# Mixture-of-experts MLP: blocks of 512 and 256 rows in a fixed mix, and expert weights computed beside the ranking

## The chip, the cores and the metric

One core of a Trainium2 chip runs the whole program. The metric is device time in microseconds, the median of a few runs; the profile is one further execution with its own time. The engines are TensorE (PE, matmuls; PEld its weight loads), VectorE (DVE), ScalarE (ACT), GpSimd (POOL) and SyncE (SP, which here only issues DMAs). Sixteen DMA engines move data between the chip's DRAM and its on-chip memory.

## The reference, cut to what matters

64 sequences of 64 tokens with 288 channels, 4096 tokens in all, pass through two transformer layers. Each layer is modulated by a condition vector (shift, scale and gate per sequence) and has attention and an MLP, both added to the residual stream `x`. Layer 0 has one MLP (288 to 1152 to 288, gelu). Layer 1 has four such MLPs, the experts, and each token goes to two of them:

```
gate_logits = xf @ w_gate                       # [tokens, 4]
topk_logits, topk_idx = top_k(gate_logits, 2)
gates = softmax(topk_logits)                    # two weights per token
cw = sum(one_hot(topk_idx, 4) * gates[..., None], axis=1)
hmid = gelu(xf @ w1[e] + b1[e]);  eo[e] = hmid @ w2[e] + b2[e]
x + g_mlp[:, None, :] * sum_e cw[:, e] * eo[e]
```

## The kernel before

The program is four blocks with a barrier of all engines between them: `attention(0)`, `mlp(0)`, `attention(1)`, `mlp(1)`. Every engine has its own instruction stream, written out in order, and semaphores connect them. Matmuls in the MLPs are done as pairs of a high and a low part (`hi`, `lo`), three products instead of one, so that float32 accuracy is kept.

**Attention.** Blocks of 256 tokens pass through a software pipeline of steps; each step does stage k of block s-k. In layer 1 the last stages also route: PE computes the four gate logits, which DVE copies into the first four columns of the token's row in `htok`; `rank(q)` on DVE finds for a group of 512 tokens (256 for the last two groups, nine groups in all, list `PLACED`) each token's two experts; `prefixes` on PE counts earlier tokens of each expert; `rows_of(q)` turns that into slot numbers `pos`; and POOL's `scatter(b)` sends each token's row, logits and token number in front, with an indirect DMA (4 per block of 256) to two slots in the DRAM table `rows1`. POOL waits in `landed()` until earlier scatters have arrived before it goes on to the next `rstd`, residual addition or copy. After the last group `block_table()` on DVE computes for each block of the second MLP its first slot and its expert.

**Second MLP.** Each expert's slots are worked in blocks of 512 (`MB`), four tiles of 128 rows. The number of blocks is fixed at 2*4096/512 + 3 = 19, which covers every way in which the tokens can be spread; a block that runs over its expert's tokens works on blank rows. For each block, whichever its expert, SP loads the 512 rows, then the expert's up weights (`load_slot_up`) and down weights (`load_slot_dn`), some 5.5 MB, into one of two slots; the up slot is free when PE has finished the up products of the block before the last, the down slot when its down products are finished and DVE has added the bias of it (`z_bias`). All of SP's DMAs go down one queue in the order of its stream.

PE walks chunks n = (block b, chunk m), m = 0 to 8: seven up matmuls of chunk n (`rows_up`, line 295), then the down products of chunk n-2 (`rows_down`, line 1723, three matmuls per tile of 128 rows), and at m = 4 to 6 the transposes of the next block's rows. ACT makes the gelu (line 1558), DVE splits it (lines 1655 and 1657). At m = 1 of the next block DVE adds the bias (`add_bias`, line 1598) into the buffer `y`, at m = 2 and 3 it multiplies with the token's expert weight and gate (`weigh`, line 1609), and POOL adds each tile to the DRAM table `total` by an indirect DMA that accumulates (line 1507). `add_bias(b)` waits until the additions of block b-1 have landed, as `y` is single.

The expert weight of a row is a softmax over its two logits. It is computed per block: `row_logits(b+1)` on DVE at m = 7, a power on POOL (line 1493), `row_weights(b+1)` on DVE at m = 8. POOL's order per block is: additions of b-1 and wait until they landed, gather of the gates of b (line 1499) and wait until they landed, power of b+1.

When the last additions have landed SP copies `total` to the output, four DMAs from DRAM to DRAM (line 1479).

Of the kernel before, what the change touches and what calls it, by code (L numbers as in the profile page):

```python
# [4 lines left out]
F32 = mybir.dt.float32  # L5
# [23 lines left out]

MB = 4 * P  # L30
MLP_BLOCKS = (TOKENS // MB, 2 * TOKENS // MB + EXPERTS - 1)
SLOT_BLOCKS = EXPERTS * TOKENS // MB + 1

# [39 lines left out]
def build(nc, x, cond, w_qkv, b_qkv, w_proj, b_proj, w_up, b_up, w_down, b_down, w_ada, b_ada,  # L73
          w_gate, out):
    ctx = ExitStack()
    with ctx:
# [47 lines left out]

        NBLK = MLP_BLOCKS[1]
        steps_of = sb("steps_of", [P, 7])
        jminus = sb("jminus", [P, NBLK, 3])
        jidx = sb("jidx", [P, NBLK])
        ecount = sb("ecount", [P, 3])
        etri = sb("etri", [P, 3, EXPERTS])  # L130
        more = sb("more", [P, EXPERTS, 7])
        nmore = sb("nmore", [P, EXPERTS])
        pre = sb("pre", [P, 3, EXPERTS])
        first = sb("first", [P, 3])
        firstj = sb("firstj", [P, 3])
        reached = sb("reached", [P, NBLK, 5])
        eidx = sb("eidx", [P, NBLK])
        base_of = beats[:, :, :, :].rearrange("p t i j -> p (t i j)")[:, 0:3 * NBLK].rearrange("p (j e) -> p j e", e=3)
# [3 lines left out]
        barred = sb("barred", [P, NBLK, EXPERTS])  # L142

        idx = [sb(f"idx{i}", [P, 4, 2], I32) for i in range(2)]
        own4 = sb("own4", [P, 4, EXPERTS])
        rest4 = sb("rest4", [P, 4, EXPERTS])
        pair = sb("pair", [P, 4, 2])
        pmax = sb("pmax", [P, 4])
        euler = sb("euler", [P, 4, 2])
        psum4 = sb("psum4", [P, 4])  # L150
# [82 lines left out]
        def wada(l, k, j, rows):  # L233
# [55 lines left out]
        lg_mm, lg_sb, route, chosen, px_mm, px_sb, pos_done, table_step, table_done = map(sem, (  # L289
            "lg_mm", "lg_sb", "route", "chosen", "px_mm", "px_sb", "pos_done", "table_step", "table_done"))  # L290
# [169 lines left out]
        def route_constants(pool):  # L460
# [11 lines left out]
            pool.memset(etri[:, :, :], 1.0).then_inc(route_const, 1)  # L472
            pool.memset(reached[:, :, 0:1], 1.0).then_inc(route_const, 1)
            pool.memset(reached[:, :, 4:5], 0.0).then_inc(route_const, 1)
            pool.memset(euler[:, :, :], 2.718281828459045).then_inc(route_const, 1)
            n = 6
# [3 lines left out]
            triangle(etri[:, :, :], [[1, 3], [-1, EXPERTS]], 0, 0)  # L480
            n += 3
            ramp(n, rank_of[:, :, :], [[1, 2], [1, EXPERTS]], 1 - EXPERTS)
            ramp(n + 1, region[:, :], [[TOKENS, EXPERTS]], 0)
            ramp(n + 2, steps_of[:, :], [[MB, 7]], MB)
            ramp(n + 3, jminus[:, :, :], [[1, NBLK], [-1, 3]], -1)
            ramp(n + 4, jidx[:, :], [[1, NBLK]], 0)
            ramp(n + 5, ecount[:, :], [[1, 3]], 1)
# [80 lines left out]
        def attention(l):  # L568
# [39 lines left out]
            with nc.Block() as block:  # L608
# [90 lines left out]
                def _(pool):  # L699
# [173 lines left out]
                def _(dve):  # L873
# [85 lines left out]
                    def rank(q):  # L959
# [14 lines left out]
                                               rank_of[:, :, :].unsqueeze(2).to_broadcast(pairs), ALU.is_equal))  # L974
                        link(dve.tensor_tensor(sel[i][:, 0:n, :], choice[i][:, 0, 0:n, :], choice[i][:, 1, 0:n, :], ALU.add))
# [3 lines left out]
                        else:  # L979
                            dve.tensor_copy(acc[i][:, :], accd[:, :]).then_inc(chosen, 1)  # L980

# [14 lines left out]
                    def block_table():  # L996
# [3 lines left out]
                        def link2(op):  # L1000
# [3 lines left out]
                        cnt = count_ps  # L1004
                        link2(dve.tensor_tensor(more[:, :, :], cnt.unsqueeze(2).to_broadcast([P, EXPERTS, 7]),
                                                steps_of[:, :].unsqueeze(1).to_broadcast([P, EXPERTS, 7]), ALU.is_gt))
                        link2(dve.tensor_reduce(out=nmore[:, :], in_=more[:, :, :], axis=AX.X, op=ALU.add))
                        link2(dve.tensor_tensor(pre[:, :, :], nmore[:, :].unsqueeze(1).to_broadcast([P, 3, EXPERTS]), etri[:, :, :], ALU.mult))
                        link2(dve.tensor_reduce(out=first[:, :], in_=pre[:, :, :], axis=AX.X, op=ALU.add))
                        link2(dve.tensor_tensor(reached[:, :, 1:4], jminus[:, :, :],  # L1010
                                                first[:, :].unsqueeze(1).to_broadcast([P, NBLK, 3]), ALU.is_ge))
                        link2(dve.tensor_tensor(firstj[:, :], first[:, :], ecount[:, :], ALU.add))
                        link2(dve.tensor_reduce(out=eidx[:, :], in_=reached[:, :, 1:4], axis=AX.X, op=ALU.add))
                        link2(dve.tensor_tensor(base_of[:, :, :], reached[:, :, 1:4],
                                                firstj[:, :].unsqueeze(1).to_broadcast([P, NBLK, 3]), ALU.mult))
                        link2(dve.tensor_reduce(out=kidx[:, :], in_=base_of[:, :, :], axis=AX.X, op=ALU.max))
                        link2(dve.tensor_tensor(kidx[:, :], jidx[:, :], kidx[:, :], ALU.subtract))
                        link2(dve.tensor_scalar(kidx[:, :], kidx[:, :], float(TOKENS // MB), float(MB), ALU.min, ALU.mult))
                        dve.scalar_tensor_tensor(out=table[:, 0, :], in0=eidx[:, :], scalar=float(TOKENS), in1=kidx[:, :],
                                                 op0=ALU.mult, op1=ALU.add).then_inc(table_done, 1)  # L1020
                        dve.tensor_copy(table[:, 1, :], eidx[:, :]).then_inc(table_done, 1)
                        link2(dve.tensor_tensor(onehot[:, :, :], reached[:, :, 0:4], reached[:, :, 1:5], ALU.subtract))
                        dve.tensor_scalar(barred[:, :, :], onehot[:, :, :], -3.0e38, None, ALU.mult).then_inc(table_done, 1)
# [15 lines left out]
                    def body(s):  # L1039
# [21 lines left out]
                        if q is not None:  # L1061
                            rows_of(q)
# [261 lines left out]
        idx_done, cw_in, pw_in, pw_done, cw_step, cw_done, g_in, add_done = map(sem, (  # L1324
            "idx_done", "cw_in", "pw_in", "pw_done", "cw_step", "cw_done", "g_in", "add_done"))
# [10 lines left out]
        def load_slot_dn(sp, i, e):  # L1336
            sp.dma_start(dn[i][:, :].bitcast(F32),
                         dn_d[bass.ds(e, 1), :, :].rearrange("o p n -> p (o n)")).then_inc(dnw_in[i], 16)

# [16 lines left out]
        def mlp(l):  # L1356
            nblk = MLP_BLOCKS[l]
            N = nblk * MCH

# [7 lines left out]
            with nc.Block() as block:  # L1367
                @block.sync
                def _(sp):
                    def load_rows(b, r0):  # L1370

                        i = b % 2
                        if l:
                            sp.dma_start(htok[:, 4 * i:4 * i + 4, 0:PAYLOAD],
                                         rows1[bass.ds(r0, MB), :].rearrange("(t p) c -> p t c", p=P)).then_inc(rows_in[l][i], 16)
# [78 lines left out]
                    else:  # L1454
# [4 lines left out]
                        sp.wait_ge(table_done, 3)  # L1459
                        for b in range(1, nblk):  # L1460
                            r0 = sp.value_load(table[0:1, 0, b:b + 1], min_val=0, max_val=(SLOT_BLOCKS - 1) * MB)
# [329 lines left out]
```

## Time and profile before

| | us |
|---|---|
| median of 3 runs (lowest, highest) | 1689.19 (1684.44, 1692.54) |
| the profiled execution's own time | 1691.01 |
| its span, first to last instruction | 1689.2 |
| PE busy, share of the span | 1561.0 (92%) |
| DVE, ACT, POOL busy | 1047.0, 692.5, 447.8 |

`attention(1)` ends and `mlp(1)` begins at about 1068 us. In the rows a line begins with its start, then its length, the engine, the kernel's line, the operation and what it writes and reads; in square brackets stands how long the engine was idle before it and what ended that. An entry of several instructions has their number behind an x. In the windows each engine's busy time is followed by its instructions, and the last three columns are PE's granted clock (1.00 is 2.4 GHz, 0.50 is 1.2 GHz), the mean busy share of the 16 DMA engines, and the GB/s that they moved.

### The profile page before, as it was taken

The numbers are of one execution on the slowest core, as the hardware profiler recorded it, in microseconds if no ns is written. First come the engines' busy times: TensorE is split into PE (matmuls) and PEld (weight loads), VectorE is DVE, ScalarE is ACT, GpSimd is POOL, SyncE is SP. The second block draws the span as 40 slices with busy tenths as digits, with TensorE's granted clock in tenths as the row PEclk, the third lists the DMA queues.
The fourth block names the chain that finished last, engine by engine and source line by source line (L and its number), as shares of the span: only waits on it lengthen the run. The fifth ranks groups of instructions, "written<-read, shape, count | busy, mean of one in ns | idle before, by whom it ended". The sixth has DMA issues, their size and how long they took to land. (4 is left out here: it accounts for less than half of the span.)

```text
span 1689.2 us, 37673 instructions
## 1 busy us (share of the span) xinstructions
PE 1561.0 (92%) x15114; PEld 1419.0 (84%) x15114; DVE 1047.0 (62%) x2526; ACT 692.5 (41%) x1639; POOL 447.8 (27%) x459
## 2 busy tenths in 40 slices
PE   7999999967999996999999996599999999999993
PEld 4799999956888895999999985488898888888992
DVE  4478787764776766677777764355555555555551
ACT  4466666643443433655555641222222222222220
POOL 1121111110110102012332325233434334434442
PEclk9999999988999997999999985699999999999996
DMA  7256677754566632133333345568778788777746
GB/s 241 40 153 172 176 192 201 188 152 131 193 208 218 219 124 71 44 86 100 114 90 100 101 150 172 213 188 270 234 250 259 204 260 255 231 232 240 247 114 144
DMA packets 134288, 294.62 MB, mean 174 GB/s; under 512 B 20689, under 2 KB 94521, under 8 KB 129122
## 3 DMA queue, kind: packets, MB, share of 16 engines
q1 hardware_dynamic: 116450, 260.15, 49.2%
q0 software_dynamic: 17664, 32.06, 8.7%
q8 instruction: 120, 1.97, 0.5%
q14 instruction: 54, 0.44, 0.1%
HBM read 218.11 MB, written 78.77 MB: 176 GB/s over the span
## 5 line engine op out<-in xcount | busy, mean ns | idle before, releaser
L295 PE MATMUL scores<-hs,up 128*128 128x512 f32 (+1 forms) x1701 | 440.8, 399 | 4.0 <-DVE hs L1575 4.0
L295 PEld LDWEIGHTS scores<-hs,up 128*128 128x128 f32 (+1 forms) x1701 | 309.8, 190 | 61.1 <-DVE hs L1575 5.0
L1558 ACT ACTIVATE gel<-scores,bup 128x512 f32<-128x512 f32 x171 | 117.8, 689 | 424.0 <-PE scores L295 424.0
L1655 DVE CAST gelu_hi<-gel 128x512 fp32r<-128x512 f32 x243 | 108.1, 445 | 286.7 <-ACT gel L1558 286.0
L295 PE MATMUL gemm<-hs,wqk 128*128 128x256 f32 (+1 forms) x1792 | 246.9, 290 | 5.5 <-ACT qkT L834 3.3
L295 PEld LDWEIGHTS gemm<-hs,wqk 128*128 128x128 f32 (+1 forms) x1792 | 226.4, 193 | 9.4 <-ACT qkT L834 4.5
L1723 PE MATMUL probT_ps<-dn,gelu_hi 128*128 128x288 f32 x972 | 207.7, 302 | 3.6 <-DVE y L1598 3.6
L1723 PE MATMUL gemm<-dn,gelu_hi 128*128 128x288 f32 x972 | 201.0, 295 | 0.0
L1723 PEld LDWEIGHTS probT_ps<-dn,gelu_hi 128*128 128x128 f32 x972 | 163.7, 189 | 19.6 <-issue 4.6
L1507 POOL DMA_INDIRECT total<-y,idx x76 | 128.1, 1686 | 173.2 <-DVE y L1609 156.4
L1657 DVE TENSOR_TENSOR gelu_lo<-gel,gelu_hi 128x512 fp32r<-128x512 f32 x243 | 168.8, 695 | 8.4
L1723 PEld LDWEIGHTS gemm<-dn,gelu_hi 128*128 128x128 f32 x972 | 156.0, 188 | 0.0
L900 DVE TENSOR_REDUCE rowmax<-scores 128x8 f32<-128x512 f32 x128 | 87.7, 685 | 105.4 <-PE scores L1143 102.4
L1723 PE MATMUL probT_ps<-dn,gelu_lo 128*128 128x288 f32 x486 | 143.4, 295 | 0.0
L1723 PE MATMUL gemm<-dn,gelu_lo 128*128 128x288 f32 x486 | 143.2, 295 | 0.0
L834 ACT ACTIVATE qkT<-gemm 128x256 f32<-128x256 f32 x256 | 92.0, 382 | 111.4 <-PE gemm L295 109.2
L751 POOL TENSOR_TENSOR X<-X,y 128x288 f32<-128x288 f32 x64 | 50.8, 811 | 312.5 <-DVE y L1073 312.1
L1143 PE MATMUL scores<-qkT,qkT 18*64 18x64 f32 x4096 | 111.9, 223 | 3.0 <-issue 2.5
L1143 PEld LDWEIGHTS scores<-qkT,qkT 18*64 18x64 f32 x4096 | 102.7, 132 | 10.7 <-issue 8.5
L1558 ACT ACTIVATE gel<-scores,bup_first 128x512 f32<-128x512 f32 x72 | 49.6, 689 | 143.6 <-PE scores L295 143.6
L712 POOL TENSOR_TENSOR rstd<-vareps,mhalf 128x2 f32<-128x2 f32 x64 | 45.9, 727 | 232.1 <-DVE vareps L919 155.4
L806 ACT ACTIVATE probT<-probT_ps 128x512 f32<-128x512 f32 x128 | 69.7, 594 | 88.6 <-PE probT_ps L1168 85.2
(182 smaller groups left out, 2481.2 us busy)
## 6 DMA issues: line engine op xcount, KB each, us to landing
dn<-dn_d SPq DMA_DIRECT2D x19, 2736.0 KB, 10.3
up<-up_d SPq DMA_DIRECT2D x19, 2304.0 KB, 9.3
rows<-blank SPq DMA_DIRECT2D x33, 588.0 KB, 9.0
moda_bc<-mod_a SPq DMA_DIRECT2D x64, 288.0 KB
modf_bc<-mod_f SPq DMA_DIRECT2D x64, 288.0 KB, 7.1
htok<-rows SPq DMA_DIRECT2D x19, 588.0 KB, 13.1
gate_bc<-gate_a SPq DMA_DIRECT2D x64, 144.0 KB
up_d<-up SPq DMA_DIRECT2D x8, 1152.0 KB, 5.6
```

The costliest lines, as they stand in the source:

```text
L295: mm = pe.matmul(dst, stationary(a, rows), moving(b, rows), start=(n == 0), stop=(n == len(PAIRS) - 1))
L712: pool.tensor_tensor(rstd[k][:, :], vareps[k][:, :], mhalf[:, :], ALU.pow).then_inc(ln_rstd[k], 1)
L751: pool.tensor_tensor(X[:, 2 * b + t, :], X[:, 2 * b + t, :], y[:, t, :], ALU.add).then_inc(x_attn, 1)
L806: act.activation(probT[t][:, c * 512:(c + 1) * 512], probT_ps[:, c * 512:(c + 1) * 512], ACT.Copy).then_inc(pt_sb, 1)
L834: act.activation(qkT[q][:, g, :], gemm[n % 2][:, 0:BLK], ACT.Copy).then_inc(qk_sb, 1)
L900: dve.tensor_reduce(out=rowmax[t][:, heads], in_=sc, axis=AX.X, op=ALU.max).then_inc(s_max, 1)
L1143: mm = pe.matmul(scores[half * SEQ:(half + 1) * SEQ, h * SEQ:(h + 1) * SEQ], qkT[Q_][rows, g, js], qkT[K_][rows, g, js], start=True, stop= ...
L1507: pool.indirect_dma_start(out=total, out_offset=bass.IndirectOffsetOnAxis(ap=idx[b % 2][:, t, 0:1], axis=0), in_=y[:, t, :], in_offset=Non ...
L1558: act.activation(gel[n % 3][:, :], up_ps[n % 2], ACT.Gelu_apprx_tanh, bias=bias[:, m:m + 1]).then_inc(gelu_sb[l], 1)
L1655: dve.tensor_copy(gelu_hi[n % 3][:, :], gel[n % 3][:, :]).then_inc(g_hi[l], 1)
L1657: dve.tensor_tensor(gelu_lo[n % 3][:, :], gel[n % 3][:, :], gelu_hi[n % 3][:, :].bitcast(F32), ALU.subtract).then_inc(g_lo[l], 1)
L1723: mm = pe.matmul(down_ps[t], a[n % 3][:, ts], w(i, m, m + 1), start=(m == 0 and q == 0), stop=(m == MCH - 1 and q == 2))
```

## The change

The second MLP's row blocks are no longer all alike. There are 22: block 0 has 256 rows, blocks 1 to 13 have 512, blocks 14 to 21 have 256 (`ENTRY`, `TILES_OF`). They cover 13*512 + 9*256 = 8960 rows instead of 19*512 = 9728. Each expert's region in `rows1` grows by 512 slots, so that four more blank stores of 588 KB are made during `attention(0)`. `block_table` deals out large blocks first and small ones for the rest; it grows from 15 to 28 operations.

The expert weights move into `attention(1)`. `rank(q)` gets four more operations, which give the gap between a token's two logits; POOL's new `odds_of(q)` makes the power of it at the top of the step in which the group is placed, behind `landed()`; DVE's new `weights_of(q)`, ahead of `rows_of(q)`, makes the four weights and writes them over the logits, so that they travel with the row. `scatter` waits for them. In the MLP what is left is a product with the expert's one-hot row and a sum.

In the MLP on POOL, gates are gathered one block earlier into two alternating buffers, without a wait behind them, and additions wait for the last block's only ahead of their own issue. Small blocks have their own buffer `ysmall`; `add_bias` waits for the additions of the last block of the same size. The bias and weighing of the last block go tile by tile.

The copy of `total` to the output is issued when all blocks but the last three (`LATE = 3`) are added, behind the last weight load in SP's stream. The last three blocks are added to the output itself; the first of them waits for the copy.

```diff
+LARGE, SMALLB = 13, 9
+STRIDE = TOKENS + MB
+SLOT_BLOCKS = EXPERTS * STRIDE // MB + 1
+NBLK = LARGE + SMALLB
+ENTRY = [LARGE] + list(range(LARGE)) + list(range(LARGE + 1, NBLK))
+TILES_OF = ([4] * (TOKENS // MB), [4 if e < LARGE else 2 for e in ENTRY])
+TILES_TO = tuple([sum(t[:b]) for b in range(len(t) + 1)] for t in TILES_OF)
+LATE = 3
...
                     def scatter(b):
                         pool.wait_ge(pos_done, group_of(b) + 1)
+                        pool.wait_ge(wt_done, group_of(b) + 1)
...
+                    def odds_of(q):
+                        n = 2 * PLACED[q][1]
+                        landed()
+                        pool.wait_ge(gap_done, q + 1)
+                        pool.tensor_tensor(odds[q % 2][:, 0:n], euler[:, 0:n], gap[q % 2][:, 0:n], ALU.pow).then_inc(odds_done, 1)
+
                     def body(s):
+                        if placed(s) is not None:
+                            odds_of(placed(s))
                         if s < NB + ST_PV:
                             for b in scattered(s, False):
                                 scatter(b)
...
+                        link(dve.tensor_tensor(second[:, 0:n, :], choice[i][:, 1, 0:n, :], lg, ALU.mult))
+                        link(dve.tensor_reduce(out=next_best[:, 0:n], in_=second[:, 0:n, :], axis=AX.X, op=ALU.add))
+                        link(dve.tensor_reduce(out=best[:, 0:n], in_=lg, axis=AX.X, op=ALU.max))
+                        dve.tensor_tensor(gap[i][:, 0:n], next_best[:, 0:n], best[:, 0:n], ALU.subtract).then_inc(gap_done, 1)
...
+                    def weights_of(q):
+                        dve.wait_ge(odds_done, q + 1)
+                        link(dve.tensor_scalar(denom[:, 0:n], odds[i][:, 0:n], 1.0, None, ALU.add))
+                        link(dve.reciprocal(share[:, 0, 0:n], denom[:, 0:n]))
+                        link(dve.tensor_tensor(share[:, 1, 0:n], odds[i][:, 0:n], share[:, 0, 0:n], ALU.mult))
+                        link(dve.tensor_tensor(shares[:, :, 0:n, :], choice[i][:, :, 0:n, :],
+                                               share[:, :, 0:n].unsqueeze(3).to_broadcast(pairs), ALU.mult))
+                        dve.tensor_tensor(htok[:, 2 * (b0 % 4):2 * (b0 % 4) + n, 0:EXPERTS], shares[:, 0, 0:n, :],
+                                          shares[:, 1, 0:n, :], ALU.add).then_inc(wt_done, 1)
...
+                            weights_of(q)
                             rows_of(q)
...
+            def sums(b, t):
+                return ysmall[:, t, :] if tiles[b] == 2 else y[:, t, :]
+            def same_sums(b):
+                return max([a + 1 for a in range(b) if tiles[a] == tiles[b]], default=0)
...
                             if b >= 2:
-                                sp.wait_ge(f2_mm[l], 4 * MCH * (b - 1))
-                                sp.wait_ge(z_bias[l], 4 * (b - 1))
+                                sp.wait_ge(f2_mm[l], MCH * to[b - 1])
+                                sp.wait_ge(z_bias[l], to[b - 1])
                             load_slot_dn(sp, b % 2, e)
-                        sp.wait_ge(add_done, 64 * nblk)
+                        sp.wait_ge(add_done, 16 * to[nblk - LATE])
                         for q in range(4):
                             rs = slice(q * TOKENS // 4, (q + 1) * TOKENS // 4)
                             sp.dma_start(out[rs, :], total[rs, :]).then_inc(out_done, 16)
                         sp.wait_ge(out_done, 64)
+                        sp.wait_ge(add_done, 16 * to[nblk])
...
-                        pool.wait_ge(g_in, 64 * (b + 1))
...
                     def add_rows(b):
-                        for t in range(4):
-                            pool.wait_ge(z_gate[l], 4 * b + t + 1)
...
-                        pool.wait_ge(add_done, 64 * (b + 1))
+                        late = b >= nblk - LATE
+                        ge(pool, add_done, 16 * to[b])
+                        if b == nblk - LATE:
+                            pool.wait_ge(out_done, 64)
+                        for t in range(tiles[b]):
+                            pool.wait_ge(z_gate[l], to[b] + t + 1)
+                            token = bass.IndirectOffsetOnAxis(ap=idx[b % 3][:, t, 0:1], axis=0)
+                            if late:
+                                pool.indirect_dma_start(
+                                    out=out, out_offset=token, in_=sums(b, t), in_offset=None, compute_op=ALU.add,
+                                    bounds_check=TOKENS - 1, oob_is_err=False).then_inc(add_done, 16)
...
-                    power(0)
+                    fetch_gates(0)
                     for b in range(nblk):
                         if b:
                             add_rows(b - 1)
-                        fetch_gates(b)
                         if b + 1 < nblk:
-                            power(b + 1)
+                            fetch_gates(b + 1)
...
                     def add_bias(b):
                         if l:
-                            ge(dve, add_done, 64 * b)
+                            ge(dve, add_done, 16 * to[same_sums(b)])
...
-                        if l and m == 8 and b + 1 < nblk:
                             row_weights(b + 1)
...
-                        for t in range(4):
+                        for t in range(tiles[b]):
                             ts = slice(t * P, (t + 1) * P)
-                            if m == 0:
-                                ge(pe, z_bias[l], 4 * (b - 1) + t + 1)
+                            if m == 0 and b:
+                                pe.wait_ge(z_bias[l], to[b - 1] + min(t + 1, tiles[b - 1]))
```

## Rows read from the trace of the kernel before

**Rows 1.** Windows: a stretch of attention(1) in its steady steps.

```profile
900.00:1000.00 100.00, 98.09 (x1519) 93.83 (x1519) 75.88 (x207) 55.72 (x154) 33.64 (x42) 1.00 0.36 109
```

**Rows 2.** Chain that ended last: the second MLP's blocks 1, 2 and 7.

```profile
1107.80 1.64 PE scores L295 x7
...
1111.02 1.62 PE scores L295 x7
...
1290.00 1.64 PE scores L295 x7
```

**Rows 3.** Waits of PE from 1100 to 1660: total us, times, longest.

```profile
PE probT_ps L1723 <- DVE y L1598: 3.6, 2, 3.1
```

**Rows 4.** Timeline of POOL: the end of attention(1).

```profile
1034.16 0.71 POOL L712 TENSOR_TENSOR rstd<-vareps,mhalf 128x2 f32<-128x2 f32 x1 [2.65 <-DVE vareps L919]
...
1038.94 0.96 POOL L720 DMA_INDIRECT rows<-htok,pos  x1 [0.31 <-issue]
1041.70 0.19 POOL L756 COPY htok<-ids 128x4 f32<-128x4 f32 x1 [1.80 <-DMA rows<-htok,pos]
1042.45 1.10 POOL L720 DMA_INDIRECT rows<-htok,pos  x1 [0.56 <-issue]
...
1061.59 0.96 POOL L720 DMA_INDIRECT rows<-htok,pos  x1 [0.30 <-issue]
```

**Rows 5.** Timeline: the start of the second MLP.

```profile
1068.23 2.80 SPq L1374 DMA_DIRECT2D htok<-rows  x2
...
1078.10 2.50 PE L295 MATMUL scores<-hs,up 128*128 128x512 f32 x5 [2.00 <-DVE hs L1575]
...
1079.30 1.67 POOL L1493 TENSOR_TENSOR pair<-euler,pair 128x8 f32<-128x8 f32 x1 [16.75 <-DVE pair L1636]
```

**Rows 6.** Timeline of DVE: two small linked operations of rows_of.

```profile
1036.09 0.19 DVE L991 TENSOR_TENSOR where<-choice,place 128x32 f32<-128x32 f32 x1
1036.31 0.19 DVE L993 TENSOR_REDUCE posf<-where 128x8 f32<-128x32 f32 x1
```

**Rows 7.** Timeline of PE: matmuls with 256 columns in attention(1).

```profile
939.11 1.91 PE L295 MATMUL gemm<-hs,wqk 128*128 128x256 f32 x14
940.85 0.38 PE L1122 MATMUL probT_ps<-ident,xh 128*128 128x128 f32 x2
```

**Rows 8.** Timeline of SP: the up weights' load for block 2.

```profile
1107.12 0.33 SPq L1330 DMA_DIRECT2D up<-up_d  x1
```

**Rows 9.** Windows: the DMA engines in block 1, the last additions, the output copy.

```profile
1110.00:1114.00 4.00, 4.00 (x27) 3.69 (x26) 1.68 (x4) 0.85 (x2) 0.00 (x0) 1.00 0.99 424
1108.00:1138.00 30.00, 30.00 (x184) 26.99 (x183) 16.13 (x40) 8.23 (x13) 10.88 (x8) 1.00 0.78 246
1663.00:1671.00 8.00, 0.00 (x0) 0.00 (x0) 0.00 (x0) 0.00 (x0) 5.41 (x4) 0.51 0.64 72
1673.00:1687.00 14.00, 0.00 (x0) 0.00 (x0) 0.00 (x0) 0.00 (x0) 0.00 (x0) 0.50 1.03 334
```

**Rows 10.** Windows: block 1 while the DMA engines have a backlog.

```profile
1108.00:1130.00 22.00, 22.00 (x134) 19.62 (x133) 11.60 (x26) 5.48 (x9) 6.73 (x4) 1.00 0.96 309
```

**Rows 11.** Timeline: the end of the program.

```profile
1660.14 0.29 PE L1723 MATMUL gemm<-dn,gelu_lo 128*128 128x288 f32 x1
...
1667.78 1.55 POOL L1507 DMA_INDIRECT total<-y,idx  x1 [0.30 <-issue]
1671.71 2.55 SPq L1479 DMA_DIRECT2D result<-total  x4
```

**Rows 12.** Windows: PE's granted clock after two gaps and after a start.

```profile
998.50:1001.00 2.50, 0.14 (x5) 0.14 (x6) 1.69 (x3) 0.00 (x0) 0.00 (x0) 1.00 0.13 45
1001.00:1014.50 13.50, 13.46 (x65) 12.30 (x62) 6.86 (x20) 4.31 (x12) 2.45 (x4) 0.50 0.60 209
1078.00:1082.50 4.50, 4.40 (x10) 3.47 (x11) 1.34 (x9) 0.69 (x1) 2.70 (x2) 0.50 1.04 291
1511.50:1514.00 2.50, 0.00 (x0) 0.00 (x0) 2.40 (x7) 0.58 (x1) 0.00 (x0) 1.00 0.66 151
```

More of the change, by code:

```diff
@@ L123, in build @@
         pos = sb("pos", [P, 2, TILES], I32)
[L125 to L127 removed]
+        steps_of = sb("steps_of", [P, 2, 8])
         jidx = sb("jidx", [P, NBLK])
[L129 to L135, printed above, removed]
+        etri = sb("etri", [P, EXPERTS, EXPERTS])
+        more = sb("more", [P, EXPERTS, 8])
+        nfull = sb("nfull", [P, EXPERTS])
+        pre = sb("pre", [P, EXPERTS, EXPERTS])
+        ends = sb("ends", [P, EXPERTS + 1])
+        nlarge = sb("nlarge", [P, EXPERTS])
+        left = sb("left", [P, EXPERTS])
+        nsmall = sb("nsmall", [P, EXPERTS])
+        sends = sb("sends", [P, EXPERTS])
+        bounds = sb("bounds", [P, NBLK, 3])
+        behind = sb("behind", [P, LARGE, EXPERTS])
+        nbehind = sb("nbehind", [P, LARGE])
+        unused = sb("unused", [P, SMALLB])
         reached = sb("reached", [P, NBLK, 5])
         eidx = sb("eidx", [P, NBLK])
[L138 removed]
         kidx = sb("kidx", [P, NBLK])
@@ L141, in build @@
         onehot = sb("onehot", [P, NBLK, EXPERTS])
-        barred = sb("barred", [P, NBLK, EXPERTS])
-        idx = [sb(f"idx{i}", [P, 4, 2], I32) for i in range(2)]
+        idx = [sb(f"idx{i}", [P, 4, 2], I32) for i in range(3)]
+        ysmall = sb("ysmall", [P, 2, D])
         own4 = sb("own4", [P, 4, EXPERTS])
[L146 to L150, printed above, removed]
+        second = sb("second", [P, 4, EXPERTS])
+        best = sb("best", [P, 4])
+        next_best = sb("next_best", [P, 4])
+        gap = [sb(f"gap{i}", [P, 4]) for i in range(2)]
+        odds = [sb(f"odds{i}", [P, 4]) for i in range(2)]
+        euler = sb("euler", [P, 4])
+        denom = sb("denom", [P, 4])
+        share = sb("share", [P, 2, 4])
+        shares = sb("shares", [P, 2, 4, EXPERTS])
         cw = [sb(f"cw{i}", [P, 4]) for i in range(2)]
@@ L1009, in block_table @@
[L1009 to L1012, printed above, removed]
+                        cnt, counts = count_ps, [P, EXPERTS, 8]
+                        large, small = slice(0, LARGE), slice(LARGE, NBLK)
@@ new lines, in block_table @@
+                        link2(dve.tensor_scalar(ends[:, 1:EXPERTS], ends[:, 1:EXPERTS], float(LARGE), None, ALU.min))
+                        link2(dve.tensor_tensor(nlarge[:, :], ends[:, 1:EXPERTS + 1], ends[:, 0:EXPERTS], ALU.subtract))
+                        link2(dve.scalar_tensor_tensor(out=left[:, :], in0=nlarge[:, :], scalar=-float(MB), in1=cnt,
+                                                       op0=ALU.mult, op1=ALU.add))
+                        link2(dve.tensor_tensor(more[:, :, :], left[:, :].unsqueeze(2).to_broadcast(counts),
+                                                steps_of[:, 1, :].unsqueeze(1).to_broadcast(counts), ALU.is_gt))
@@ new lines, in block_table @@
+                        link2(dve.tensor_reduce(out=nsmall[:, :], in_=more[:, :, :], axis=AX.X, op=ALU.add))
+                        link2(dve.tensor_scalar(nsmall[:, 0:1], nsmall[:, 0:1], 1.0, None, ALU.max))
+                        link2(dve.tensor_tensor(pre[:, :, :], nsmall[:, :].unsqueeze(1).to_broadcast([P, EXPERTS, EXPERTS]), etri[:, :, :], ALU.mult))
+                        link2(dve.tensor_reduce(out=sends[:, :], in_=pre[:, :, :], axis=AX.X, op=ALU.add))
+                        link2(dve.tensor_copy(bounds[:, large, :], ends[:, 1:EXPERTS].unsqueeze(1).to_broadcast([P, LARGE, 3])))
@@ L1595, in add_bias, with weigh @@
                         db = dn[b % 2][:, DB:DB + D].bitcast(F32) if l else dnraw[0][:, DB:DB + D]
-                        for t in range(4):
-                            dve.wait_ge(f2_mm[l], 4 * (MCH * b + MCH - 1) + t + 1)
-                            dve.tensor_tensor(y[:, t, :], down_ps[t], db, ALU.add).then_inc(z_bias[l], 1)
-                    def weigh(b, t0):
+                        for t in range(tiles[b]):
+                            dve.wait_ge(f2_mm[l], downs(MCH * b + MCH - 1) + t + 1)
+                            dve.tensor_tensor(sums(b, t) if l else y[:, t, :], down_ps[t], db, ALU.add).then_inc(z_bias[l], 1)
+                            if b == nblk - 1:
+                                weigh(b, (t,))
+                    def weigh(b, ts):
                         if l:
-                            dve.wait_ge(g_in, 64 * (b + 1))
+                            dve.wait_ge(g_in[b % 2], 16 * sum(tiles[b % 2:b + 1:2]))
                             dve.wait_ge(cw_done, b + 1)
@@ L1692, in rows_T @@
                             pe.wait_ge(m_lo[l], 3 * b + 1)
-                        for t in range(4):
+                        for t in range(tiles[b]):
                             row = htok[:, 4 * i + t, H0:]
```

191 lines of the change are left out of this document (98 added, 93 removed).

## The prediction

> **What bounds the kernel now.** I read the windows by stretch first, then the chain that ended last, then the timelines of the places where the change adds or removes a wait. In attention(1) PE is busy 98 of 100 us and DVE 76 [rows 1]: PE sets the pace and DVE has a quarter of its time free. In the second MLP the chain of waits is PE from chunk to chunk. Six blocks take 1290.00 - 1107.80 = 182.2 us, 30.37 each; a chunk takes 3.22, of which 1.64 are the seven up matmuls and so 1.58 the twelve down matmuls [rows 2]; nine chunks leave 1.4 of the 30.37 for twelve transposes. PE waits for DVE 3.6 us in all [rows 3]. So 18 blocks from 1107.7 to PE's end at 1660.4 are almost pure matmul time, and what the change saves there is matmul time, unless something else takes its place. After 1660.4 come 28.8 us without matmuls: the last additions, their landing, then the copy [rows 11].
>
> The rival for the bound is the DMA queue. Over one block's 30 us the DMA engines are busy 0.78, 23.4 us [rows 9]. These split as follows. The last four additions, alone, take 0.64 of 8 us, 5.1 [rows 9]. The stretch up to 1130 holds 0.96 * 22 = 21.1 [rows 10]; the gates come after it, so they are 23.4 - 21.1 = 2.3. Loading 512 rows (0.6 MB, the size of a blank store) at the copy's 334 GB/s is 1.8. What is left, 14.2, is a block's weights, and that is the part that doesn't shrink with the rows.
>
> **Small blocks on PE.** Fourteen matmuls of 256 columns take 1.74 us from start to start, 0.87 for seven [rows 7], against 1.64 at 512. Down matmuls halve, 0.79. A small block is 9 * (0.87 + 0.79) + 0.7 = 15.6. ACT and DVE have the same instructions at half the width; even at full width they fit (PE waits for them only 3.6 us in 18 blocks), so I add nothing.
>
> **Small blocks on the DMA engines.** 14.2 + (5.1 + 2.3 + 1.8)/2 = 18.8, more than 15.6. I take 18.8 as the period of a small block in a row of them. Its floor is PE's 15.6; above it is 21 (second rival). With S the start of block 14 on PE: the up load of block 15 goes out about when S comes (in block 1: issued at 1107.12, data from 1108 [rows 8, 9]), the down load after the bias of block 13. Weights 14.2, four tiles of additions 5.1 and gates 1.2 end at S + 0.4 + 20.5 = S + 20.9. PE wants the down weights after three ups and two downs, 4.2 into block 15. Block 14 takes 7.8 + 2 * 1.58 + 7 * 0.79 + 0.7 = 17.2, so at S + 21.4: no wait yet. From there each block needs 18.8 of DMA: the down weights of block 21 land at S + 20.9 + 6 * 18.8 - 2.6 = S + 131.1. The 2.6 are two tiles of additions of block 19, which wait for the copy. SP isn't held by the stall, as its waits belong to the block before.
>
> **The copy.** It stands in SP's queue behind the last down load, so it ends a copy's work later: 1.03 * 14 = 14.4 [rows 9], plus an estimated 0.5 until its semaphore: S + 146.0. Whether the engines take it behind the weights or mixed with them, this sum of work is the same. Only then may POOL add block 19: two issues, the second 1.9 after the first, landing 3.9 after that (1667.78 to 1671.71 [rows 11]): S + 151.8. `add_bias(20)` shares `ysmall` with it and stands on DVE at m = 1 of block 21; behind it queue every later gelu split and so PE. With the bias (0.5) PE goes on at S + 152.3, having nine downs and six ups left, 12.3. After such a gap the clock is at 1.2 GHz; at the MLP's start it stayed there for 4.5 us of matmuls [rows 12], which costs 2.25. PE ends at S + 166.9. Without the copy's wait it would end at S + 131.1 + 12.3 = S + 143.4: 23 us of the copy come back as a stall.
>
> **The tail.** Last bias and weighing 1.0, two issues, landing 3.9, and about 1.2 to the end of the span: 7.6 after PE, where before it was 28.8.
>
> **The end of attention(1).** POOL sets it: 16 scatters back to back, 1.27 apart, from 1042.45 to 1061.59, then 5.7 to the barrier's end and the first load [rows 4, 5]. The change puts a `landed()` and a power between blocks 12 and 13 and again between 14 and 15. Landing takes 2.76 from the last issue's start (1038.94 to 1041.70), the power 0.71 for two elements [rows 4]; with two gaps of 0.17 and less the usual 1.27 that is +2.5, twice. A small linked DVE operation is 0.22 [rows 6]: four more in `rank` shift everything by 0.9, and the last scatter also waits for `weights_of` and `rows_of`, nine operations, 2.0. Sum +7.9: the first load at 1076.1 instead of 1068.2. `block_table`, 28 * 0.22 = 6.2, runs beside the last four scatters (5.1) and the 5.7 behind them; if the barrier turns out not to be POOL's, up to 1.1 more.
>
> **The steady steps of attention(1).** Seven groups add 9 * 0.22 = 2.0 us of DVE each, and POOL's power (four elements, between 0.71 for two [rows 4] and 1.67 for eight [rows 5]) delays the scatter, the next `rstd` and `ln1` behind it. DVE's free quarter covers it [rows 1]. I take 0.5 for all; bounds 0 and 7 * 3 = 21, if all of it reaches PE. The blank stores, four more beside 33, are off the path: 0, at most some 3.
>
> **Block 0.** From the first load to the first up matmul it takes 9.9 [rows 5]; with half the rows I take two thirds, 6.7 (bounds 5 and 9.9). Then 9 * 0.87 + 7 * 0.79 + 1.4 + 2.25 for the slow clock = 17.0. Block 1 starts at 1076.1 + 6.7 + 17.0 = 1099.8, before 1107.7. Its weights, 16 to 20 us after the first load, are there.
>
> **Large blocks.** 13 * 30.37, less 1.6 (two small downs) and 0.7 (small transposes): 392.5, so S = 1492.3. POOL's and DVE's per-block chain through gates and power goes; its 3.6 us [rows 3] aren't in 30.37.
>
> **Sum.** 1492.3 + 166.9 + 7.6 + 0.5 = 1667.3 against the span's 1689.2: -21.9, 1.3%. From block 1 to PE's end it is 559 against 553: the 768 rows that are saved go to DMA waits and the copy, and the gain is the tail (-21) and block 0 (-15), less the end of attention (+8). The profiled execution's own time, 1691.0, is 1.8 above both its span and the runs' median, so the median forecast is 1667.
>
> **A rule of the skill against a row.** The trace shows 424 GB/s at a DMA share of 0.99 while weights alone are loaded [rows 9]. The Trainium skill, "DMA: Bandwidth & Descriptors", Specifications, gives about 358 GB/s as the limit of a core's HBM traffic; the measurement differs. By that figure 5.5 MB of weights would take an estimated 15.4 in place of 14.2, a small block 20.0, and the sum would be 1674.
>
> **Rivals.** *Loads keep up (0.12).* Small blocks run at PE's 15.6: down weights of block 21 at S + 111.9, the copy's stall as before, 1648. For it: weights at 424 GB/s. Against: additions, gates and rows in the same engines.
>
> *Loads are slower together (0.13).* While additions are in flight the mean is 309 GB/s [rows 10]; if a small block's 6.4 MB all go at that, its period is 21 and the time 1667 + 6 * 2.2 = 1680. For it: additions take 5.1 us for 0.6 MB. Against: a small block has half as many.
>
> *Attention pays (0.06).* POOL's power ahead of the scatter holds `rstd` in each of seven steps by 3 us: 1688, no change. Against: DVE's slack.
>
> *The clock falls in the small blocks (0.07), slower.* PE idles some 3 us in each. A gap of 2.5 us that ended at 1001 was followed by 13.5 us at 1.2 GHz; one of the same length from 1511.5 was spent at 2.4 GHz to its end [rows 12]. With h us at 1.2 GHz the period is 15.6 + h/2 where that exceeds 18.8. The gain is gone at 22.4, so from h = 13.6 on, just the row's 13.5; with the clock low throughout the period is 31, and the time 1738.
>
> **Chances and range.** Forecast 0.60 (1655 to 1678), the rivals as given, 0.02 for anything else. 0.5% (8.4 us) is about what a measurement can tell from no change, so faster means under 1680.7: 0.60 + 0.12 + half of 0.13: 0.78. Same: the other half, and attention: 0.13. Slower: the clock and the rest, 0.09. The range 1646 to 1686 leaves out the clock, most of the attention rival and the lowest part of the first.
>
> **What would show it.** Right: scatter groups of POOL at the end of attention with gaps of about 2.5 us more; a first MLP load near 1076; a DMA share near 1 and PE busy about 0.83 through blocks 15 to 20; PE idle for some 20 us in block 21, ended by `y` or `ysmall` after the copy; no copy after the last matmul. Wrong: small blocks at 15.6 or above 21 us, half clock in them, or longer steps in attention(1).

## The result and the profile after

The changed kernel takes 1667.4 us (median of 4 runs, 1666.7 to 1668.6) beside 1687.2 for the kernel before on the same chip: ratio 0.988, 95% interval 0.985 to 0.991. The forecast was 1667, with 1646 to 1686 around it. The profiled execution took 1667.3, its span 1665.6.

Busy times, and the DMA engines over 40 equal slices, from the page of the changed kernel:

```profile
PE 1525.2 (92%) x15123; PEld 1402.0 (84%) x15123; DVE 1033.3 (62%) x2547; ACT 693.6 (42%) x1678; POOL 399.1 (24%) x439
...
DMA  8256766685466752123434425296877868769993
GB/s 240 45 155 171 177 174 174 185 239 166 133 221 222 227 171 73 27 71 79 116 116 116 116 79 205 79 339 216 282 215 251 274 198 270 246 216 359 360 370 90
```

The last three slices with a 9 lie in the row of small blocks: the DMA engines are full there, as otherwise only in the slice where the second MLP starts. What PE waits for in it (total us, times, longest), and the windows of blocks 15 to 19:

```profile
PE probT_ps L1807 <- DVE ysmall L1702: 28.8, 7, 17.5
```

```profile
1515.00:1533.00 18.00, 14.77 (x120) 14.54 (x118) 8.57 (x26) 5.45 (x13) 5.49 (x4) 1.00 1.04 366
1533.00:1551.00 18.00, 16.93 (x123) 16.73 (x123) 9.35 (x28) 5.45 (x13) 5.18 (x4) 0.91 1.03 360
1551.00:1569.00 18.00, 15.49 (x123) 15.30 (x123) 9.50 (x29) 5.45 (x13) 5.17 (x4) 1.00 1.02 356
1569.00:1587.00 18.00, 16.99 (x123) 16.79 (x123) 9.69 (x28) 5.39 (x13) 5.17 (x4) 0.91 1.04 361
1587.00:1605.00 18.00, 15.49 (x123) 15.29 (x123) 9.46 (x28) 5.51 (x14) 5.19 (x4) 1.00 1.03 355
```

A block takes 18 us, in which PE works 15.5, or 17 where part of the block ran at 1.2 GHz, as here:

```profile
1571.00:1574.00 3.00, 3.00 (x15) 3.00 (x15) 1.29 (x3) 0.47 (x1) 2.04 (x2) 0.50 1.03 401
```

Before, PE waited only 3.6 us for `y` in all of this MLP [rows 3]. The chain of work that ended last says what a block's 18 us are made of (start, length, what):

```profile
1573.58 13.46 DMA total<-ysmall,idx
1590.02 1.65 issue
1591.68 13.45 DMA total<-ysmall,idx
1608.46 25.59 DMA result<-total
1635.30 1.54 issue
1636.85 3.94 DMA result<-ysmall,idx
...
1653.42 2.03 PE probT_ps L1807 x15
```

The bias of block b-1 stands on DVE until the additions of b-2 have left `ysmall`. They land 13.5 us after their second issue; from the bias to that issue it is 4.6 more (1568.96 to 1573.58), and the sum is 18.1. In block 21 the copy into `out` (`result` here) is ahead of the additions: it lands 25.6 us after its last issue, at 1634.05, and only then POOL adds block 19. The bias, on DVE's timeline:

```profile
1587.06 0.82 DVE L1702 TENSOR_TENSOR ysmall<-probT_ps,dn 128x288 f32<-128x288 f32 x2 [0.81 <-DMA total<-ysmall,idx]
1605.15 0.82 DVE L1702 TENSOR_TENSOR ysmall<-probT_ps,dn 128x288 f32<-128x288 f32 x2 [2.33 <-DMA total<-ysmall,idx]
1640.81 0.82 DVE L1702 TENSOR_TENSOR ysmall<-probT_ps,dn 128x288 f32<-128x288 f32 x2 [17.18 <-DMA result<-ysmall,idx]
```

The end of attention(1), POOL's timeline, answers to [rows 4]:

```profile
1037.30 0.70 POOL L737 TENSOR_TENSOR rstd<-vareps,mhalf 128x2 f32<-128x2 f32 x1 [0.70 <-DVE vareps L953]
...
1052.23 0.72 POOL L763 TENSOR_TENSOR odds<-euler,gap 128x2 f32<-128x2 f32 x1 [1.88 <-DMA rows<-htok,pos]
...
1065.05 0.72 POOL L763 TENSOR_TENSOR odds<-euler,gap 128x2 f32<-128x2 f32 x1 [2.02 <-issue]
1067.76 1.04 POOL L746 DMA_INDIRECT rows<-htok,pos  x1 [1.99 <-DVE pos L1047]
```

The two powers now stand between the scatters, each behind a wait of about 2 us, and the last group waits 2 us more for its positions. SP's first load of the second MLP comes 41.05 us after that `rstd`, where it was 34.07:

```profile
1078.35 2.74 SPq L1470 DMA_DIRECT2D htok<-rows  x2
```

### The profile page after: what moved, and what is told of

Same layout as the page of the kernel before. It is cut to its first block and busy times, and to the rows that moved or that the text cites. A ratio compares the mean times of both kernels' runs of the same rounds, so it can differ in the third digit from the quotient of the medians.

```text
span 1665.6 us, 37893 instructions
## 1 busy us (share of the span) xinstructions
PE 1525.2 (92%) x15123; PEld 1402.0 (84%) x15123; DVE 1033.3 (62%) x2547; ACT 693.6 (42%) x1678; POOL 399.1 (24%) x439
## 5 line engine op out<-in xcount | busy, mean ns | idle before, releaser
L318 PE MATMUL scores<-hs,up 128*128 128x512 f32 (+3 forms) x1890 | 426.0, 366 | 3.3 <-DVE hs L1679 3.3
L1744 DVE CAST gelu_hi<-gel 128x512 fp32r<-128x512 f32 (+1 forms) x270 | 108.7, 402 | 319.5 <-ACT gel L1662 308.0
L1662 ACT ACTIVATE gel<-scores,bup 128x512 f32<-128x512 f32 (+1 forms) x198 | 119.0, 601 | 413.7 <-PE scores L318 413.7
L1807 PE MATMUL probT_ps<-dn,gelu_hi 128*128 128x288 f32 x1080 | 233.3, 305 | 28.8 <-DVE ysmall L1702 28.8
L1746 DVE TENSOR_TENSOR gelu_lo<-gel,gelu_hi 128x512 fp32r<-128x512 f32 (+1 forms) x270 | 165.5, 613 | 9.3
L1807 PE MATMUL gemm<-dn,gelu_hi 128*128 128x288 f32 x756 | 156.2, 295 | 0.0
L1807 PEld LDWEIGHTS gemm<-dn,gelu_hi 128*128 128x128 f32 x756 | 121.0, 188 | 0.0
L1612 POOL DMA_INDIRECT total<-y,idx x52 | 82.2, 1581 | 125.9 <-DVE y L1715 114.0
L1807 PE MATMUL gemm<-dn,gelu_lo 128*128 128x288 f32 x378 | 111.3, 295 | 0.0
L1807 PEld LDWEIGHTS probT_ps<-dn,gelu_lo 128*128 128x128 f32 x540 | 103.1, 191 | 0.0
```

The costliest lines, as they stand in the source:

```text
L318: mm = pe.matmul(dst, stationary(a, rows), moving(b, rows), start=(n == 0), stop=(n == len(PAIRS) - 1))
L1612: pool.indirect_dma_start(out=total, out_offset=token, in_=sums(b, t), in_offset=None, compute_op=ALU.add).then_inc(add_done, 16)
L1662: act.activation(gel[n % 3][:, cols], up_ps[n % 2][:, cols], ACT.Gelu_apprx_tanh, bias=bias[:, m:m + 1]).then_inc(gelu_sb[l], 1)
L1744: dve.tensor_copy(gelu_hi[n % 3][:, cols], gel[n % 3][:, cols]).then_inc(g_hi[l], 1)
L1746: dve.tensor_tensor(gelu_lo[n % 3][:, cols], gel[n % 3][:, cols], gelu_hi[n % 3][:, cols].bitcast(F32), ALU.subtract).then_inc(g_lo[l], 1)
L1807: mm = pe.matmul(down_ps[t], a[n % 3][:, ts], w(i, m, m + 1), start=(m == 0 and q == 0), stop=(m == MCH - 1 and q == 2))
```

## The experiments

The theory after the result: a row of small blocks asks as much of the DMA engines as they give; the single tile `ysmall` is where the backlog reaches PE; the early copy comes back as a stall. The rivals: the chain through `ysmall` is slow by itself; the copy is worth its place; the new work at the end of attention(1) decides. Each result is given as a ratio to the kernel before on the same chip.

**Two tiles for the small sums.**

```
 ...
 def sums(b, t):
+    if tiles[b] == 2 and tiles[:b].count(2) % 2:
+        return moda_bc[:, 0, t * D:(t + 1) * D]
     return ysmall[:, t, :] if tiles[b] == 2 else y[:, t, :]
 def same_sums(b):
-    return max([a + 1 for a in range(b) if tiles[a] == tiles[b]], default=0)
+    same = [a + 1 for a in range(b) if tiles[a] == tiles[b]]
+    keep = 2 if tiles[b] == 2 else 1
+    return same[-keep] if len(same) >= keep else 0
```

> The sums of the small blocks alternate between `ysmall` and the tile of attention's modulation, which the second MLP doesn't use; so the bias of small block b waits for the additions of b - 2, no longer b - 1. Theory A (the DMA engines are full, share 1.03, and `ysmall` is only the place where the backlog shows): the period of blocks 15 to 20 stays at 18.0 us, within 0.5, and PE waits for down weights or up weights instead. The bias of block 20 no longer needs block 19's additions, so most of the copy's stall of 17 us passes behind the last matmul, where the additions of 20 and 21 follow those of 19: about 1656. Theory B (the chain bias, weighing, issue, landing 13.5 us later, bias is the limit by itself): the period falls to 16.0 or less, and the time to 1648 or less.

Measured: 1657.9, ratio 0.979 (0.975 to 0.984). PE's waits from block 14 on, and DVE's timeline of the bias of blocks 15, 16 and 20:

```profile
PE probT_ps L1811 <- DMA dn<-dn_d: 8.5, 5, 2.0
PE probT_ps L1811 <- DVE gelu_lo L1750: 1.3, 1, 1.3
PE probT_ps L1811 <- DVE moda_bc L1706: 0.2, 1, 0.2
```

```profile
1535.70 0.81 DVE L1706 TENSOR_TENSOR ysmall<-probT_ps,dn 128x288 f32<-128x288 f32 x2
...
1554.67 0.81 DVE L1706 TENSOR_TENSOR moda_bc<-probT_ps,dn 128x288 f32<-128x288 f32 x2
...
1622.84 0.81 DVE L1706 TENSOR_TENSOR moda_bc<-probT_ps,dn 128x288 f32<-128x288 f32 x2
```

The wait moves to the down weights, as theory A says, the copy's stall leaves the row, and the time is 2 us above the 1656 that A gave. A's period of 18.0 is missed: the four blocks from the bias of 16 to that of 20 take 68.2 us, 17.0 each. With the block before them, which took 19.0 at a granted clock of 0.91, five take 17.4 each. So the one tile had cost 0.6 to 1 us a block. Theory B's 16 is not reached.

**Fewer weights.**

```
-load_slot_dn(sp, b % 2, e)
+load_slot_dn(sp, b % 2, e, b > LARGE + 2)
 def load_slot_dn(sp, i, e, light=False):
+    c0 = DB if light else 0
+    sp.dma_start(dn[i][:, c0:]..., dn_d[bass.ds(e, 1), :, c0:]...)
 ...
```

> Blocks 16 to 21 load only the bias columns of the down weights (288 of 5,472), so their down products use what blocks 14 and 15 left in the two buffers; instructions, waits and additions are as before. Theory A (the additions of a small block take 13.5 us to land because the weights fill the same engines): landing falls to 4 to 7 us, the wait for `ysmall` goes, the period is PE's 15.6 to 16.2, the copy lands sooner because it has no weights ahead of it, and the time is 1632 to 1642. Theory B (additions of one small block take 13.5 us whatever else is loaded): landing and the period of 18.0 stay, and only the copy's stall gets shorter: 1655 to 1667.

This kernel leaves out the down weights of blocks 16 to 21, so its output is not the reference's; its time shows what their loads cost. Measured: 1652.8, 0.976 (0.971 to 0.981). The bias on DVE's timeline, and the landing of the `ysmall` additions from 1550 to 1605, first in the changed kernel, then here:

```profile
1557.01 0.81 DVE L1703 TENSOR_TENSOR ysmall<-probT_ps,dn 128x288 f32<-128x288 f32 x2
...
1603.99 0.81 DVE L1703 TENSOR_TENSOR ysmall<-probT_ps,dn 128x288 f32<-128x288 f32 x2
```

```profile
DMA to landing us min/median/max: 13.3/13.6/13.8
...
DMA to landing us min/median/max: 7.0/7.3/7.7
```

Three blocks in 46.98 us are 15.66 each, PE's floor, with one tile as before. Landing fell from 13.6 to 7.3 us, a little above theory A's 4 to 7: the weights make the additions slow. Theory A holds for the period. It missed the time by 11 us: the bias of block 15 still waited 8.1 us for block 14's additions, and the copy, behind the up weights of block 21, landed at 1627.0 and still held PE for 14.2.

**Straight into `out`.** The copy and the wait for it are gone too.

```
-sp.dma_start(total[b * BLK:(b + 1) * BLK, :]...
+sp.dma_start(out[b * BLK:(b + 1) * BLK, :]...
-late = b >= nblk - LATE
+late = True
 ...
```

> Attention(1) stores its rows into `out` instead of `total`, every addition goes into `out` with the bounds check, and the copy is gone. Theory A (the 17.5 us wait of PE in block 21 is the copy alone): the wait falls to the 1 to 2 us of the other small blocks, nothing else moves, and the time is 1649 to 1652. Rival (with the copy out of the way the down weights of block 21 or the additions of block 19 are late by themselves, or additions with a bounds check are slower in all 22 blocks): 1655 or more.

Measured: 1652.1 (1651.1 to 1652.7), 0.977 (0.973 to 0.981). PE's waits:

```profile
PE probT_ps L1800 <- DVE ysmall L1695: 17.3, 7, 7.5
```

In block 21 the bias waited 2.4 us in place of 17.2; the longest wait is now that of block 15's bias, which comes out between 3.4 and 8.5 us in the runs with one tile (what decides it is open). Theory A at its upper edge: the copy alone is the stall, and bounds checks cost nothing that shows.

**The copy last**, as before (`LATE = 0`).

> All additions go into `total`, and the copy follows the last of them, as in the kernel before; everything else is as changed. Theory A (the early copy comes back in full as a stall): PE's wait in block 21 falls by 16 us, the time behind the last matmul rises from 10 to 27 to 29, and the total is 1665 to 1670, no different from the changed kernel. Rival (the early copy is worth part of its 14 us): 1675 to 1685.

Measured: 1663.5 (1656.0 to 1670.7), 0.984 (0.978 to 0.989), an interval that overlaps the changed kernel's, and 1.5 us below theory A's range. PE's waits:

```profile
PE probT_ps L1807 <- DVE ysmall L1702: 10.7, 6, 4.0
PE probT_ps L1807 <- DMA dn<-dn_d: 2.7, 1, 2.7
```

The stall is gone (28.8 us of waits became 13.4) and comes back behind the last matmul: the last bias is at 1636.7, the end at 1661.7, 26 us after PE's end where A had 27 to 29. Putting the copy under the matmuls gained nothing.

**Control.** The changed kernel again, beside the next three.

> The changed kernel itself once more, beside the next three, as their control: 1663 to 1670. With the same code up to block 14, the runs so far put the first up load of block 1 between 1098.9 and 1107.8, so a single profiled execution says nothing about 3 us there; its steps (from POOL's last power of `rstd` to the first load, from the first load to block 1) should repeat within 1 us.

Measured: 1670.5 (1662.6 to 1675.9), 0.989 (0.986 to 0.992), 0.5 us above the expected range. From the last `rstd` to the first load it took 41.0 us, as in the first profile. That `rstd` itself comes anywhere from 1035.6 to 1044.6 in six kernels with the same code up to there.

**Odds without the wait.**

```
 def odds_of(q):
     n = 2 * PLACED[q][1]
-    landed()
     pool.wait_ge(gap_done, q + 1)
```

> The power of the odds no longer waits until the scattered rows have landed; the last two scatters' `landed()` for `rstd` and the additions stay. Theory A (each of the two waits at the end of attention(1) costs about 2.5 us on POOL's path): from the last `rstd` to the first load 36 instead of 41 us, and the time 5 us below the control. Rival (POOL then stands at the same place for gap, weights or positions from DVE, or at its next `landed()`): 39 to 41 us, and no difference from the control.

Measured: 1663.6 (1654.5 to 1671.1), 0.985 (0.983 to 0.988); the interval overlaps the control's. POOL's timeline:

```profile
1051.75 0.74 POOL L762 TENSOR_TENSOR odds<-euler,gap 128x2 f32<-128x2 f32 x1
...
1062.58 0.72 POOL L762 TENSOR_TENSOR odds<-euler,gap 128x2 f32<-128x2 f32 x1
1065.30 1.04 POOL L746 DMA_INDIRECT rows<-htok,pos  x1 [2.00 <-DVE pos L1046]
```

From `rstd` to the first load 37.1 us, 3.9 less than the control: the two waits are real, at 1.9 each. The 2.5 of theory A was the prediction's price for a wait together with its power of 0.7; the powers and the 2 us for positions stay.

**Another order of the blocks.**

```
-ENTRY = [LARGE] + list(range(LARGE)) + list(range(LARGE + 1, NBLK))
+PAIR = SMALLB - 1
+ENTRY = [LARGE] + list(range(LARGE - PAIR)) + [e for k in range(PAIR)
+                   for e in (LARGE - PAIR + k, LARGE + 1 + k)]
```

> Only the order of the blocks changes: block 0, five large ones, then eight pairs of a large and a small one; the copy still comes with the last three blocks late. Theory A (a row of small blocks asks more of the DMA engines, 17 to 18 us a block, than PE's 15.6, while a large one leaves them some 7 us of 30.4 free): PE waits nowhere in the pairs, a pair takes 46 us, additions land within the next block, the copy runs beside the last large block, and the time is 1630 to 1638. Rival (additions and weights of a small block crowd the engines in any order, or the additions of the large block before are late for the next): pairs of 48 us or more, 1645 or more.

Measured: 1634.2 (1630.5 to 1637.0), 0.968 (0.966 to 0.970). Six pairs, in one window:

```profile
1305.00:1580.00 275.00, 274.90 (x1841) 254.79 (x1839) 151.96 (x363) 83.60 (x156) 94.47 (x72) 1.00 0.91 305
```

PE is busy 274.9 of 275 us; the DMA engines have a tenth left, and PE's clock stays at 2.4 GHz. From the bias of one small block to that of the sixth after it, a pair takes 45.7:

```profile
1305.38 0.82 DVE L1703 TENSOR_TENSOR ysmall<-probT_ps,dn 128x288 f32<-128x288 f32 x2
...
1579.59 0.81 DVE L1703 TENSOR_TENSOR ysmall<-probT_ps,dn 128x288 f32<-128x288 f32 x2
```

The same instructions and the same bytes as in the control, 36 us less: the order was the cost, the row's periods and the copy's stall together.

**The winners together**: this order, `out`, and the odds without the wait.

> The alternating order, all additions straight into `out` without a copy, and the power of the odds without its wait: the parts that cost most, together. If the three are independent, and the alternating order has already hidden the copy, it is the time of the alternating order alone less 5 us for the odds and 0 to 3 for the copy: 1625 to 1632. Rival (the copy's traffic still costs something in the alternating order, or additions into `out` with a bounds check cost more): outside that.

Measured: 1628.4 (1619.2 to 1635.6), 0.9645 (0.961 to 0.968), the lowest median of the study, in an interval that overlaps the alternating order's alone. From the last bias to the end of the span it takes 8.8 us (1617.89 to 1626.7), in the alternating order with its copy 11.7 (1620.46 to 1632.2): the hidden copy still delayed the last additions by 3.

**The weights part alone**: 19 blocks of 512 rows, the table of before, `LATE = 0`.

> One part of the change alone: the expert weights are computed with the ranking and sent with the rows, and gates and index tiles have the new buffers, but the second MLP keeps 19 blocks of 512 rows and copies at the end. Theory A (this part costs 7 us at the end of attention(1) and gives back PE's 3.6 us of waits for the weighed sums): 3 us above the kernel before, so 1688 to 1696 where that stands at 1689, no difference; the whole gain of the change is then the small blocks'. Rival (the power, the softmax and the gates that go out of the second MLP had held up more than PE's wait shows, at its start above all): 1682 or less.

Measured: 1694.9, ratio 1.0039 (1.0019 to 1.0059): 6 us slower, where theory A had 3 and no difference that shows. The last `rstd` and SP's first load:

```profile
1036.61 0.69 POOL L731 TENSOR_TENSOR rstd<-vareps,mhalf 128x2 f32<-128x2 f32 x1 [0.69 <-DVE vareps L947]
...
1077.14 2.76 SPq L1440 DMA_DIRECT2D htok<-rows  x2
```

That is 40.5 us (+6.5). PE no longer waits for `y`, and the 18 blocks took 4.1 us less. In this profile the `rstd` itself is 2.5 us later than before; this kernel has the four further blank stores too (below). Sending the weights with the rows doesn't pay for itself here. Beside the kernel with the copy last (0.984) the small blocks are worth 2.0%, some 34 us.

**A row with two tiles and no copy** (the first and the third experiment together).

> Small blocks still in a row, but with two sum tiles and all additions into `out`: neither the one tile nor the copy can hold PE. Theory A (with both gone the row is limited by its loads, 17.0 us a block as with two tiles alone): the wait is for down weights, the period 17.0, and the time 1640 to 1648, some 7 us below the additions into `out` alone and 10 above the alternating order. Rival (without the copy's and the late additions' traffic the loads keep up): the period 15.7, 1634 or less.

Measured: 1644.4 (1639.0 to 1645.5), 0.972 (0.968 to 0.976): the time that theory A gave, but not its period. PE's waits, and a window of the row:

```profile
PE probT_ps L1804 <- DMA dn<-dn_d: 7.2, 5, 2.5
```

```profile
1547.00:1567.00 20.00, 17.52 (x130) 17.31 (x130) 9.99 (x31) 5.44 (x13) 5.18 (x4) 0.91 1.03 351
```

The wait is for down weights, but the period is 18.2 (bias from 1530.22 to 1621.05 in five blocks), not 17.0. The granted clock was 0.90 or 0.91 in three of these five blocks, which took 19.1 to 19.4; the other two, at 1.00, took 17.3 and 15.8. In the first experiment it fell in one of five, which took 19.0 beside 17.0. So the longer period goes with more blocks in which the clock fell. Whether the slow clock makes the block longer, or the longer waits here (up to 2.5 us, there 2.0) bring the slow clock, is open; the two also ran on different chips.

## Why the prediction was right, and where not

- **End of attention(1).** Forecast +7.0 from the last `rstd` to the first load; measured 41.05 - 34.07 = +6.98, and +6.5 with the weights part alone. The parts fit too: a wait with its power makes the gap between two scatters 2.5 to 2.6 longer, and the wait for positions is 2.0. The first load came at 1078.35 and not 1076.1; these 2.2 us lie ahead of that `rstd` (blank stores, below).
- **Block 0 and the large blocks.** Block 0 was to take 23.7 us from the first load and took 23.2 (PE's first matmuls of block 1 at 1101.55). The 13 large blocks were to take 392.5 and took 391.7, so S is 1493.2 against 1492.3. (The second line of [rows 2] is block 1's second chunk, as the prediction reads it, not block 2.)
- **Blank stores.** I put the four further ones at 0, at most 3. They stand at the end of attention(0), ahead of loads of `modf_bc` in SP's stream (347.31 and 362.37; before, the last went out at 326.16), and DVE waits for these loads, once before and three times after (total us, times, longest, from 345 to 395):

```profile
DVE htok L942 <- DMA modf_bc<-mod_f: 3.7, 1, 3.7
...
DVE htok L976 <- DMA modf_bc<-mod_f: 6.9, 3, 2.4
```

  From the third-last `rstd` of attention(0) to the last it takes 25.2 us in place of 22.0, and 24.8 to 26.6 in the other ten traces with these stores. So the term was some 3 us; no run takes the stores out alone.
- **Small blocks.** Forecast 18.8 us, measured 18.1: right kind, size 4% too large. The step that was wrong is what arrives last. I had the down weights; it is the additions. I priced their landing at the 3.9 us of an empty queue, the only one in the rows, and didn't carry the full engines over to them: 13.5. The trace of before had one among loads: the last addition of a block went out at 1124.58, and POOL went on when it had landed, 6.9 us later:

```profile
1124.58 1.55 POOL L1507 DMA_INDIRECT total<-y,idx  x1 [0.30 <-issue]
1131.46 1.02 POOL L1499 DMA_INDIRECT gate_bc<-gate_f,idx  x1 [5.32 <-DMA total<-y,idx]
```

  The sum of DMA work was too large as well: half the additions, the gates and the rows were to add 4.6 to 14.2 of weights; with two tiles, where PE waits for loads, a block takes 17.0 to 18.2, so they add 2.8 to 4.0.
- **The copy.** S + 146.0 forecast, S + 140.8 measured (1634.05). The down weights of block 21 landed at S + 128.3 (15.3 after their issue at 1606.18) where I had 131.1, and the copy 12.5 behind them where I had 14.9. PE goes on at S + 148.2 (forecast 152.3) and takes 14.0 us to its end where I had 14.6, the slow clock included. That the early copy comes back as a stall was right: PE stood 17.5 us where I had 23. That it then gains nothing was already in the forecast's terms, which I didn't add up: without the stall PE ends at S + 143.4, and with the tail of before, 28.8, that is S + 172.2, against S + 174.5. With the copy last the time is no worse.
- **Tail.** 7.6 forecast (with the issues 1.9 apart its terms make 8.0), 10.1 measured (1655.45 to 1665.6): last bias and weighing take turns, 2.0 in place of 1.0; the last issue, at 1659.41, lands after 2.7 in place of 3.9, and from there to the end it is 3.5 in place of 1.2.
- **Sum.** +0.9 at S, -4.7 at PE's end, +2.5 in the tail and -0.5 for the steady steps, which showed nothing clear of the scatter: 1.8 below the 1667.3 that the terms gave for the span. The forecast took that for the median too, and the profiled execution's time is 1.7 above its span, so the median of 1667.4 comes nearer than the terms do. Errors of both signs; the closeness is partly luck.
- **Rivals.** Loads that keep up with PE's 15.6: no, 18.1. Loads at 309 GB/s together: no, 359 while full. The clock: a wait of 2.4 us (bias at 1568.96) was followed by a block in which PE worked 1.5 us longer, 3 us at 1.2 GHz, in every other block. In this kernel it is hidden under the period (18.1 with it, 17.9 and 18.1 without), far from the 13.6 that I gave as its break-even. Attention's steady steps: from PE's first matmul of attention(1) to the last `rstd` it took 383.3 us before, 385.5 after, and 381.9 to 386.9 in the other ten traces, so nothing shows.

The row of the changed kernel moves 355 to 366 GB/s, with two sum tiles 376 over 70 us:

```profile
1535.00:1605.00 70.00, 63.20 (x492) 62.31 (x491) 37.86 (x112) 21.53 (x52) 20.84 (x17) 0.98 1.04 376
```

The Trainium skill's figure of about 358 GB/s for a core ("DMA: Bandwidth & Descriptors", Specifications), by which the sum was 1674, is a stack's bandwidth halved between two cores; here one core runs. The first measurement is close by, the second above it, so the measurement differs.

## What to carry to other kernels

Halving the rows of a block halves its matmuls but not its weights: before putting such blocks in a row, compare a block's transfers with its matmul time, and if they don't fit, alternate them with blocks that leave the engines idle. A transfer moved under the matmuls is only hidden if nothing that PE needs waits behind it; better, make it unnecessary. A store added to a queue delays the loads behind it: see whether an engine waits for them. A landing time read in an empty queue is a lower bound for the same transfer among others.

## What had not been expected of the hardware

Two indirect additions of 128 rows land 3.9 us after the second issue with the engines nearly idle, 7.3 with the down weights left out (share 0.87), and 13.5 beside all weights (share 1.03). The same code up to one point reached it anywhere within 9 us in six kernels, nearly half of what this change gains: parts must be timed from an event near them, not from the start.
